# A value product of an attention step moved between the step's two pairs of score matmuls

## The diff under test

In each step the value product is issued between the score matmuls of heads 0, 1 and those of heads 2, 3. The second ring slot comes right behind the value product, and the third behind the second pair of scores. The matmuls, their shapes and the waits in front of each stay as they are.

```diff
                         if h % 2:
                             last.then_inc(s_scores, 1)
-                            ring_entries(s * SLOTS + h // 2)
-                    if s >= 2:
-                        values_product(i, r, s - 2)
-                    elif not first:
-                        values_product(i, r - 1, NS - 2 + s)
-                    ring_entries(s * SLOTS + 2)
+                            ring_entries(s * SLOTS + h - 1)
+                        if h == 1:
+                            if s >= 2:
+                                values_product(i, r, s - 2)
+                            elif not first:
+                                values_product(i, r - 1, NS - 2 + s)
+                            ring_entries(s * SLOTS + 1)
```

## The program it belongs to

```python
h = _layernorm(x, axis=-1) * (1 + ca) + sa
Q, K, V = split_heads(h @ W_q.T), split_heads(h @ W_k.T), split_heads(h @ W_v.T)   # 16 heads x 8
Q = _rope(Q, pos); K = _rope(K, pos)
score = jnp.einsum('bnqd,bnkd->bnqk', Q, K) / jnp.sqrt(jnp.float32(D_K))
score = jnp.where(causal[None, None], -jnp.inf, score)
attn = jax.nn.softmax(score, axis=-1)
out = jnp.einsum('bnqk,bnkd->bnqd', attn, V)
x = x + ga * (out.transpose(0, 2, 1, 3).reshape(b, s, D_MODEL) @ W_o.T)
...
```

## The kernel as it stood

| | |
|---|---|
| median of 3 runs | 917.93 us (914.96 to 921.73) |
| profiled execution | 917.17 us, span 915.5 us |
| TensorE busy | 798.4 us, 87% |
| VectorE busy | 625.8 us, 68% |
| ScalarE busy | 514.3 us, 56% |
| GpSimd busy | 312.9 us, 34% |
| chain that ended last, shares | TensorE 69%, VectorE 8%, issue 7%, DMA 7%, ScalarE 4% |

### Profiler output for the unedited kernel

The page is one execution under the profiler, slowest core; times in us unless marked ns, Lnnn a source line. Parts: engine busy times, 40 slices in busy tenths (PEclk is TensorE's granted clock), DMA queues, the critical chain, the costliest instruction groups (busy, mean ns, idle before and its releaser), DMA issues.

```text
span 915.5 us, 19774 instructions
## 1 busy us (share of the span) xinstructions
PE 798.4 (87%) x5168; PEld 442.8 (48%) x5169; DVE 625.8 (68%) x1970; ACT 514.3 (56%) x969; POOL 312.9 (34%) x491
## 2 busy tenths in 40 slices
PE   3954879999999999999999999976887999999980
PEld 2523123333333333333333333564676987999970
DVE  5844969888879888988898887457667333333453
ACT  3742127666666666666566667784442555666650
POOL 1321812222112211121112211140763788655662
PEclk9986559999989999999899999987999999999995
DMA  6144241132203220222022300970222323221524
GB/s 203 45 100 106 102 103 27 29 54 54 42 13 53 53 46 8 53 53 50 5 53 53 54 2 3 196 135 0 67 83 68 79 80 81 67 63 58 153 89 141
DMA packets 58746, 62.31 MB, mean 68 GB/s; under 512 B 8809, under 2 KB 50409, under 8 KB 56361
## 3 DMA queue, kind: packets, MB, share of 16 engines
q1 hardware_dynamic: 52930, 50.04, 25.6%
q0 software_dynamic: 4480, 9.64, 2.9%
q10 hardware_dynamic: 1264, 1.84, 0.6%
HBM read 37.55 MB, written 23.55 MB: 67 GB/s over the span
## 4 chain that ended last, share of the span: by engine, by line
PE 69%; DVE 8%; issue 7%; DMA 7%; ACT 4%; SPq 2%; POOL 2%; ACTq 0%; DVEq 0%; POOLq 0%
PE ps L1554 14%; PE ps L1501 14%; PE ps L1579 13%; PE ps L1735 8%; PE ps L1746 5%; DMA k_parts_scratch<-qk_parts 5%; PE ps L1756 2%; PE ps L1650 2%; PE ps L1642 2%; PE ps L1474 2%; PE ps L1531 2%; SPq L488 2%; DVE leftmax L1095 1%; PE ps L1723 1%; DMA routed_results_scratch<-y_s,s_dest 1%
## 5 line engine op out<-in xcount | busy, mean ns | idle before, releaser
L844 ACT ACTIVATE probs<-ps 128x1024 f32<-128x1024 f32 (+3 forms) x384 | 298.6, 813 | 194.1 <-PE ps L1579 193.2
L1091 DVE CUSTOM_DVE_ANT_0 junk<-ps,tri 128x128 f32<-128x128 f32 (+3 forms) x512 | 221.6, 487 | 39.5 <-PE ps L1501 24.7
L1501 PE MATMUL ps<-ka,qa 72*128 72x512 bf16 (+3 forms) x768 | 225.7, 349 | 10.2 <-DVE rowmax L1091 8.7
L677 POOL TENSOR_SCALAR_AFFINE_SELECT probs<-probs 128x512 f32<-128x512 f32 x128 | 81.5, 637 | 397.0 <-ACT probs L844 397.0
L1579 PE MATMUL ps<-qa,ka 75*128 75x512 bf16 (+3 forms) x768 | 192.0, 334 | 4.7 <-DMA qa<-mparts 4.5
L1554 PE MATMUL ps<-probs,v 128*32 128x512 f32 (+3 forms) x1536 | 169.2, 514 | 1.9 <-POOL probs L677 1.9
L1095 DVE TENSOR_REDUCE leftmax<-ps 128x1 f32<-128x512 f32 x256 | 162.2, 684 | 5.1 <-PE ps L1501 4.9
L1501 PEld LDWEIGHTS ps<-ka,qa 72*128 72x128 bf16 x768 | 67.2, 99 | 178.7 <-DVE rowmax L1091 79.4
L1579 PEld LDWEIGHTS ps<-qa,ka 75*128 75x128 bf16 x768 | 71.8, 100 | 86.0 <-ACT probs L844 33.8
L744 POOL DMA_INDIRECT routed_results_scratch<-y_s,s_dest x76 | 76.3, 1003 | 46.6 <-issue 40.5
L685 POOL DMA_INDIRECT slot_rows_scratch<-rows,slot x64 | 63.1, 986 | 57.6 <-DVE slot L1292 39.4
(11 more groups left out here) (184 smaller groups left out, 1025.1 us busy)
## 6 DMA issues: line engine op xcount, KB each, us to landing
qa<-q_parts_scratch SPq DMA_DIRECT2D x48, 192.0 KB
slot_rows_scratch<-cst SPq DMA_DIRECT2D x1, 5396.0 KB, 34.0
srow<-slot_rows_scratch SPq DMA_DIRECT2D x76, 71.0 KB
ka<-k_parts_scratch SPq DMA_DIRECT2D x32, 128.0 KB
q_parts_scratch<-qk_parts SPq DMA_DIRECT2D x12, 256.0 KB
k_parts_scratch<-qk_parts SPq DMA_DIRECT2D x12, 256.0 KB
ka<-k_parts_scratch SPq DMA_DIRECT2D x16, 192.0 KB
xs<-in_x SPq DMA_DIRECT2D x4, 512.0 KB, 9.3
```

What stands on the lines that cost most here:

```text
L677: nc.gpsimd.affine_select(out=p, in_=p, compare_op=ALU.is_ge, fill=0.0, base=0, pattern=[[0, HQ], [1, T]], channel_multiplier=-1).then_inc ...
L844: nc.scalar.activation(probs[s % 4][:, 2 * h:2 * h + 2, 0:CH - q0], ps[:, 2 * h:2 * h + 2, q0:CH], ACT.Exp, scale=SCALE).then_inc(s_exp, 1)
L1091: last = V.tensor_tensor_reduce(out=junk[:, bank - 5, at:at + w], in0=src, in1=tri[:, CH - w:CH], scale=1.0, scalar=LOW, op0=ALU.add, op1= ...
L1501: last = MM(ps[:, bank, at:at + w], qa[m][0:KR, h * S + q * T:h * S + (q + 1) * T], ka[m][0:KR, h * S + k0:h * S + k0 + w], start=True, st ...
```

## Expected

TensorE was taken as the bound of attention: stalls of one microsecond a quad, 16 us in 16 quads, less 6 us from VectorE catching up, leave 10 us. Forecast 928 us, range 915 to 938.

## Timing with the edit

Run time went up by 1.9%.

| | before | changed |
|---|---|---|
| median | 917.18 us of 10 runs | 935.76 us of 10 runs (927.31 to 940.66) |
| ratio | | 1.0191, 95% interval 1.0146 to 1.0237 |
| profiled execution, span | 917.17, 915.5 us | 935.69, 934.0 us |
| TensorE busy | 798.4 us | 802.7 us |
| first score matmul to last copy of bank 4 | 124.9 to 601.8 us | 124.2 to 620.5 us |

The change made the kernel slower by 1.9%, about 18 us, and all of it lies in the attention: the part behind it takes the same time.

The account below looks back on a forecast made before the run.

Parts of the forecast that it names:

- TensorE as the bound: In attention TensorE was taken as the bound, busy 97.46 of 100 us, so the 10 us left lie on the path.
- The stalls for the copy: Value products of steps 2 and 6 wait for ScalarE's copy of bank 4: 0.6 and 0.4 us, 16 us in 16 quads.
- The new order costs nothing as such: In attention, the order is the old cycle turned half a step; it can gain only idle time, under 3 us in 100.
- what VectorE gives back: In attention, VectorE catches up during the stalls and later waits for ring banks shrink: 6 us taken back.
- The masks: Masks in attention have over a microsecond in hand and were to cost nothing.
- The strongest other way: In attention, stalls replace ring bank waits; better spread exponentials give back some 7 us: near 911 us, no separate chance given.

## Afterwards

### Why the prediction was right, and which of its terms were off

The main cause of the 1.9% is one wait. The value product that begins a new chunk needs ScalarE's copy of the finished one; moving the product ahead of a pair of scores brought it up earlier, while the copy, queued behind the exponential of a pair that now comes later, ended later. TensorE, the bound of the attention, waits 14.3 us for it in 28 places where it had waited in none. The measure without the clock is the distance, at full clock, between the same copies of neighbouring quads, two of which lie inside each turn of the loop over quads: 28.70 and 28.56 us before, 29.25 and 29.48 us after. With the copy moved between the two exponentials and the new order kept, the wait is gone and the distances are 28.34 and 28.25 us. In the five of its ten executions with a mean granted clock of 0.914 or more, that kernel took 0.9977 (0.9922 to 1.0033) of the time before; in the other five, at 0.878 to 0.908, it took 927.75 to 954.27 us, for a reason that isn't known. With the old order and only the copy put off, the kernel takes 1.0130 (1.0055 to 1.0204) of the time before, and the distances are those of the changed kernel, 29.22 and 29.45 us.

Point by point:

- TensorE as the bound, so that each of its waits shows: right. It was busy 97.46 of 100 us and fell to 95.53.
- The stalls for the copy: 0.6 us in step 2 and 0.4 us in step 6 were forecast from the old rows by moving each piece by the length of what passes it. The trace shows 0.68 and 0.41 us in one quad, and 14.3 us in all where 16 were summed.
- The new order costs nothing as such: right at full clock. With the old place back in the two steps that need the copy alone, and ten of twelve steps reordered, the distances are 28.56 and 28.71 us, as before, and the kernel took 911.70 us, a ratio of 0.9953 (0.9909 to 0.9998). Its median clock was 0.9325 against 0.925, so the small gain isn't shown to be one of the order.
- The step that failed is what VectorE gives back: it was to catch up during the stalls, and 6 us were taken off them for it. TensorE's wait for row maxima did fall by 2.9 us (8.7 to 5.8), but not through the stalls. With the copy between the exponentials and no stall it is 6.0 us; with the old order, the later copy and 9.8 us of stalls it is 8.4 us. So it comes with the new order, and the stalls gave back at most 0.3 us.
- What a stall costs: nearly its whole length. In the changed kernel the two distances hold 0.9 and 1.1 us of stalls, and moving the copy between the exponentials shortens them by 0.91 and 1.23 us. In the old order with the later copy they hold 0.6 and 0.8 us and grow by 0.52 and 0.89 us. The changed kernel's distances grow by less than its stalls, 0.55 and 0.92 us, or 11.8 us over 16 quads, because the new order makes the rest of a quad some 0.3 us shorter. Over the whole attention the change costs 12 us without the clock, where 10 were forecast.
- The masks were to cost nothing, which was a little wrong. TensorE's waits for them rose from 1.9 to 3.5 us, nearly all in one wait of 3.0 us in the first quads.
- The term that was missing is the clock. The forecast of 928 us lies 8 us under the measured 936. In 42 executions of the kernel before, the mean granted clock had a median of 0.925 (0.916 to 0.934), in 16 of the changed one 0.9205 (0.913 to 0.930), and within either kernel 0.01 of clock goes with about 8 us. The difference is then worth 3.6 us. Two traces of each kernel show that the same program's half-clock stretches cost 17.3 or 23.4 us, and 25.9 or 19.8 us, so part of it is chance. The other edits had medians from 0.911 to 0.9325, so part of it may go with the kernel, by a cause that no run here shows. Then 12 us of the order and its stalls and 3.6 us of clock make 15.6 us, and what is left to the 17.5 us of the ratio lies inside its interval of 1.0146 to 1.0237.
- The strongest other way, 911 us, was said to come if the stalls fell on waits for ring banks, and if better spread exponentials removed small waits before scores, worth 7 us. The first half fell, as the stalls were paid. The second half had nothing to take: TensorE's matmuls waited 0.2 us for exponentials before scores in the whole kernel before. Yet with the new order and the early copy the two distances are 0.33 us shorter in the mean, 5 us over 16 quads if all gain as much. The changed kernel too gets a quarter of its stalls back, and the old order with the later copy gets nothing, so the gain goes with the new order. What shortens the quad isn't settled.

### What to carry to other kernels

When a piece of work is moved forward in the bound engine's program, follow two distances for each buffer that it needs: how much earlier it comes up, and how much later its releaser ends because of what the piece has overtaken. Here there was 0.5 us in hand, and the two together used it up and 0.5 us more. The mend can lie on the other engine: the copy needed only the product and could stand ahead of the second exponential, which took the whole loss back at full clock, though half of that kernel's executions met a lower clock and were slower. A stall on the bound engine is not repaid because another engine catches up meanwhile: here 9.8 us of stalls shortened the wait for VectorE by 0.3 us.

### What the runs showed of the hardware

The granted clock of TensorE can take long to come back although the engine is busy nearly all the time. The attention starts at 0.50 of full speed, the 1.2 GHz level. In the changed kernel the clock had been there since 94 us, with TensorE 23.46 of 30 us busy, and idle for 3.6 us just before the first scores, which waited for a transfer. In one trace of the changed kernel it stayed there for some 25 us at 19.81 of 20 us busy (124 to 144 us), and in another execution of the same kernel it rose to 2.4 GHz within about 10 us. The Trainium skill says, on its page "TensorE: Matmul & The Clock Gate", in the section "Part 1: The HAM clock gate", that the number of matmuls at the lower level before the rise is run-variable; these traces agree, with 25 us of matmuls at that level in one and about 10 us in the other.

Each turn of the loop over quads leaves TensorE idle for some 2 us (5.84 of 8 us busy from 424 to 432 us in the kernel before), and the clock falls there in most turns. How long it stays down differs as much: with the copy between the exponentials, one fall lasted from about 258 to 280 us with TensorE busy throughout, here in windows of 10 us:

```profile
260.00:270.00 10.00, 10.00 (x48) 3.39 (x47) 5.07 (x16) 3.22 (x6) 1.91 (x3) 0.50 0.22 38
270.00:280.00 10.00, 10.00 (x39) 3.00 (x38) 5.90 (x19) 4.70 (x6) 0.00 (x0) 0.54 0.00 1
```

Executions of the kernel before lie up to 1.5% apart, and the time goes with the clock (908.4 us at 0.934 and 921.8 us at 0.918 or 0.919); those of the kernel with the copy between the exponentials lie 5% apart (908.73 us at 0.926, 954.27 us at 0.878). Differences of 1% were read here from distances at full clock, which repeat to 0.02 us, and not from the medians alone.
